# First cross attention of a four-part block rewritten: centred keys instead of normalised rows, preparation two batches ahead, weight quantisation placed between softmaxes

**Profile.** How to read it: one execution, slowest core, us unless ns; L and a number is a source line. 1 busy time by engine, 2 the same in 40 slices (tenths; PEclk the granted TensorE clock), 3 DMA queues, 4 the chain that set the end, 5 groups by cost and what they waited for, 6 DMA issues and landing times. The chain is left out here.

```text
span 919.3 us, 14368 instructions
## 1 busy us (share of the span) xinstructions
PE 674.5 (73%) x5260; PEld 374.0 (41%) x5260; DVE 703.1 (76%) x1170; ACT 598.3 (65%) x784; POOL 330.4 (36%) x353
## 2 busy tenths in 40 slices
PE   4655007676857774769989887999998477879796
PEld 2322003333323332435654555465555144545453
DVE  3886977999999999687785589476451478989884
ACT  2546428999795989378884688399554055656574
POOL 1110460343468556365283167021112013323232
PEclk9977557999797997869999998999999888989899
DMA  8710030000000000432231012022100000000001
GB/s 330 260 46 0 0 118 20 1 0 1 1 1 0 1 1 1 134 105 89 77 113 32 1 65 76 13 86 70 36 2 1 32 1 0 35 24 23 23 36 46
DMA packets 21726, 43.68 MB, mean 48 GB/s; under 512 B 3872, under 2 KB 8480, under 8 KB 20768
## 3 DMA queue, kind: packets, MB, share of 16 engines
q1 hardware_dynamic: 21664, 42.85, 13.7%
HBM read 38.61 MB, written 4.19 MB: 47 GB/s over the span
## 5 line engine op out<-in xcount | busy, mean ns | idle before, releaser
L1338 DVE TENSOR_REDUCE c_nmax<-c_s 128x1 f32<-128x384 f32 (+3 forms) x176 | 108.6, 633 | 83.6 <-PE c_s L1548 83.4
L1450 ACT ACTIVATE c_probs<-c_e 128x512 f32<-128x512 f32 (+1 forms) x176 | 94.4, 558 | 56.7 <-PE c_e L1578 55.6
L1046 PE MATMUL b_y<-w2q,b_q2T 128*128 128x512 bf16 x256 | 72.6, 438 | 53.5 <-ACT b_q2T L971 28.0
L1273 POOL TENSOR_TENSOR c_psum<-c_probs 128x1536 f32<-128x1536 f32 x16 | 55.8, 3490 | 155.7 <-ACT c_probs L1450 155.7
L1976 PE MATMUL d_gu<-gateq,d_xqT 128*128 128x352 bf16 x512 | 94.8, 336 | 13.4 <-DVE d_h L1777 12.4
L1545 PE MATMUL c_s<-c_kT,c_qaT 96*128 96x128 f16 (+3 forms) x256 | 73.8, 321 | 19.7 <-DVE c_nmax L1338 18.2
L1020 PE MATMUL b_up<-shared,b_xqT 128*128 128x512 bf16 x256 | 71.3, 404 | 2.6 <-ACT b_h L937 2.6
L1576 PE MATMUL c_e<-c_qaT,c_kT 98*128 98x512 f16 (+3 forms) x256 | 69.7, 306 | 4.1 <-ACT c_qaT L1437 3.6
L1905 ACT ACTIVATE d_sg<-d_gu,d_dq 128x352 f32<-128x352 f32 x64 | 35.3, 553 | 53.9 <-PE d_gu L1976 53.9
L1976 PEld LDWEIGHTS d_gu<-gateq,d_xqT 128*128 128x128 bf16 x512 | 49.8, 103 | 50.1 <-DVE d_h L1777 18.3
L1046 PEld LDWEIGHTS b_y<-w2q,b_q2T 128*128 128x128 bf16 x256 | 25.8, 108 | 92.2 <-issue 39.3
(11 more groups left out here) (233 smaller groups left out, 1849.4 us busy)
## 6 DMA issues: line engine op xcount, KB each, us to landing
c_stage<-in_gateT SPq DMA_DIRECT2D x16, 704.0 KB, 4.1
c_stage<-in_downT SPq DMA_DIRECT2D x6, 768.0 KB, 4.4
a_wf<-in_w1T SPq DMA_DIRECT2D x2, 2048.0 KB, 13.3
a_wf<-in_w2T SPq DMA_DIRECT2D x2, 2048.0 KB, 8.3
out<-xs SPq DMA_DIRECT2D x16, 256.0 KB, 2.0
xs<-in_x SPq DMA_DIRECT2D x1, 3072.0 KB, 14.8
xs<-in_x SPq DMA_DIRECT2D x1, 1024.0 KB, 5.3
a_ctxT<-in_ctxT SPq DMA_DIRECT2D x1, 1024.0 KB, 7.2
```

Of the source, the lines that this page charges most:

```text
L1046: last = nc.tensor.matmul(y_ps[:], q2T[:, n % 2, c, :], w2q[:, c, :], start=(c == 0), stop=(c == IC - 1))
L1273: nc.gpsimd.tensor_tensor(psum[:], region(slot, 0)[:, :, P:], region(slot, 1), ALU.add).then_inc(psum_ready, 1)
L1338: nc.vector.tensor_reduce(nmax[:, G % 2, i, n:n + heads], s_ps[u % 2][:, 0:heads * (i + 1) * P].rearrange("p (n k) -> p n k", n=heads), ax ...
L1450: nc.scalar.activation(probs[:, G % 2, at:at + width], e_ps[fill % 3][:, 0:width], ACT.Exp).then_inc(e_read, 1)
```

**Starting point.**

| | us |
|---|---|
| median of 3 runs | 921.85 (921.52 to 922.08) |
| the profiled execution, its own time | 921.24 |
| span of that execution in the trace | 919.3 |
| busy in the span: TensorE / VectorE / ScalarE / GpSimd | 674.5 / 703.1 / 598.3 / 330.4 |

**Computes.**

```python
def _L0_xattn_ref(p, k_v, W_k, b_k, ln_gamma, ln_beta):   # p is _layernorm(x), eps 1e-5
    EPS = 1e-06
    kv = k_v @ W_k.T + b_k                                # 512 keys x 128
    out = jnp.einsum('bij,bjd->bid', p, kv)
    sim = jnp.einsum('bid,bjd->bij', out, kv) * IMAGE_DIMS ** (-0.5)
    mu = jnp.mean(sim, axis=-1, keepdims=True)
    var = jnp.var(sim, axis=-1, keepdims=True)
    sim = (sim - mu) * jax.lax.rsqrt(var + EPS) * ln_gamma + ln_beta
    return jax.nn.softmax(sim, axis=-1)

x = x + jnp.tanh(g_xattn[0]) * _L0_xattn_ref(_layernorm(x), ctx_512, ...)

def weight_quant(w):      # for w1 (2048 x 512) and w2 (512 x 2048) of the next part
    scale = 1.0 / jnp.clip(jnp.mean(jnp.abs(w)), 1e-5)
    return jnp.clip(jnp.round(w * scale), -1.0, 1.0) / scale
```

**Change tried.** The keys are centred over their 512 positions (`centred`: the sum comes out of ScalarE's eviction of the keys). The mean of a row then drops out of the first product, and the mean of the similarities is zero, so TensorE turns the raw rows and VectorE neither writes normalised rows nor takes statistics of the similarities: ScalarE squares each similarity tile and sums it, and one small instruction makes the variance of two tiles, with the row's own variance in the epsilon. VectorE then makes one pass with scale and gamma out of PSUM, and one that adds beta and takes the maximum together. GpSimd's power takes two tiles at a time. Keys, rows and projections of batch b+2 are made within batch b. The two weight matrices get their scales separately, as soon as their magnitudes are complete; ScalarE scales 5 chunks and stores 3, GpSimd scales 3 and stores 5, VectorE clips all 8. Loops are written out, and the rows arrive in four transfers between those of the weights. The core of the diff; the lines taken away are those of the kernel shown above:

```diff
...
+    TOTAL, PAIRS = BATCH * TILES, BATCH * TILES // 2
+    W_CHUNKS, SIMS, SLOTS = 8, 4, 6
+    SPREAD = SEQ * EPS_SIM
...
+    prep = g["prep"]
+    gamma, beta, kvT = prep.turned[:, 0, :], prep.turned[:, 1, :], prep.xw
+    junk, junk2 = t("junk", [P, INNER], bf16), prep.xsin
     xT = t("xT", [P, CH, SEQ])
...
+    MAGNITUDES = (((), (0, 1)), ((2,), (3, 4)), ((5, 6), (7,)), ((), ()))
...
+            sp.dma_start(ident[:], a["identity"]).then_inc(ident_loaded, 16)
+            rows(0)
...
+            weights(0)
+            rows(1)
+            weights(1)
+            rows(2)
+            weights(2)
+            rows(3)
+            weights(3)
...
+            def statistics(b):
+                dve.wait_ge(rows_loaded[b], 16)
+                for n in range(b * TILES, (b + 1) * TILES):
+                    last = small.mark(nc.vector.bn_stats(bn[:, n, :], xs[:, n, :]))
+                dve.wait_ge(step, last)
+                for n in range(b * TILES, (b + 1) * TILES):
+                    last = small.mark(nc.vector.bn_aggr(mv[:, n, :], bn[:, n, :]))
+                dve.wait_ge(step, last)
+                c = slice(b * TILES, (b + 1) * TILES)
+                nc.vector.tensor_scalar(least[:, c], mv[:, c, 1], SPREAD, SPREAD * EPS_IN, ALU.mult, ALU.add).then_inc(least_ready, 1)
+            def centred(b):
+                dve.wait_ge(kvT_ready, b + 1)
+                last = small.mark(nc.vector.tensor_scalar(kmean[:, b:b + 1], ksum[:, b:b + 1], 1.0 / SEQ, None, ALU.mult))
+                dve.wait_ge(step, last)
+                if b >= 2:
+                    dve.wait_ge(sim_done, (b - 1) * TILES)
+                nc.vector.tensor_scalar(kvcT[:, b % 2, :], kvT[:], kmean[:, b:b + 1], None, ALU.subtract).then_inc(kvc_ready, 1)
+            def variances(p):
+                if not p < PAIRS:
+                    return
+                c = cols(p)
+                dve.wait_ge(squared, 2 * p + 2)
+                dve.wait_ge(least_ready, p // 2 + 1)
+                nc.vector.scalar_tensor_tensor(out=ve[:, c], in0=squares[:, c], scalar=1.0 / SEQ, in1=least[:, c],
+                                               op0=ALU.mult, op1=ALU.add).then_inc(ve_ready, 1)
+            def sloped(n):
+                dve.wait_ge(rs_ready, n // 2 + 1)
+                if n >= SLOTS:
+                    dve.wait_ge(x_ready, n - SLOTS + 1)
+                nc.vector.scalar_tensor_tensor(out=v[:, n % SLOTS, :], in0=sim[n % SIMS][:], scalar=rs[:, n:n + 1], in1=gamma,
+                                               op0=ALU.mult, op1=ALU.mult).then_inc(sim_read, 1)
+            def shifted(n):
+                dve.wait_ge(sim_read, n + 1)
+                at = v[:, n % SLOTS, :]
+                nc.vector.tensor_tensor_reduce(at, at, beta, -1.0, 3.0e38, ALU.add, ALU.min, nmax[:, n:n + 1]).then_inc(v_ready, 1)
+            def shares(p):
+                c = cols(p)
+                dve.wait_ge(exp_ready, 2 * p + 2)
+                last = small.mark(nc.vector.reciprocal(rsum[:, c], esum[:, c]))
+                dve.wait_ge(step, last)
+                last = small.mark(nc.vector.tensor_scalar(share[:, c], rsum[:, c], gate4[:, 0:1], None, ALU.mult))
+                dve.wait_ge(step, last)
+            def residual(n):
+                nc.vector.scalar_tensor_tensor(out=xs[:, n, :], in0=v[:, n % SLOTS, :], scalar=share[:, n:n + 1], in1=xs[:, n, :],
+                                               op0=ALU.mult, op1=ALU.add).then_inc(x_ready, 1)
+            def finished(p):
+                shares(p)
+                residual(2 * p)
+                residual(2 * p + 1)
...
+            def clip(k):
+                dve.wait_ge(chunk_stage[k], 1)
+                nc.vector.tensor_scalar(wf[:, k, :], wf[:, k, :], MAGIC + 1.0, MAGIC - 1.0, ALU.min, ALU.max).then_inc(chunk_stage[k], 1)
...
+            centred(0)
+            statistics(0)
...
+            for b in range(BATCH):
+                variances(2 * b)
+                if b == 0:
+                    centred(1)
+                elif b + 2 < BATCH:
+                    centred(b + 2)
+                variances(2 * b + 1)
+                if b == 0:
+                    bias_parts()
+                else:
+                    finished(2 * b - 1)
+                if b == 2:
+                    weight_scale(0)
+                for p in range(2 * b, 2 * b + 2):
+                    for n in (2 * p, 2 * p + 1):
+                        sloped(n)
+                    for n in (2 * p, 2 * p + 1):
+                        shifted(n)
+                if b == 0:
+                    centred(2)
+                if b + 1 < BATCH:
+                    statistics(b + 1)
+                if b == 3:
+                    clip(1)
+                    weight_scale(1)
+                    clip(2)
+                finished(2 * b)
+                if b == 1:
+                    weight_sum(0)
+                if b == 2:
+                    weight_sum(1)
+            clip(0)
+            clip(3)
+            finished(PAIRS - 1)
+            for k in range(4, W_CHUNKS):
+                clip(k)
...
+            def scale(k):
+                pool.wait_ge(winv_ready, k // CH + 1)
+                nc.gpsimd.tensor_scalar(wf[:, k, :], wf[:, k, :], winv[:, k // CH:k // CH + 1], MAGIC,
+                                        ALU.mult, ALU.add).then_inc(chunk_stage[k], 1)
+            def store(k):
+                pool.wait_ge(chunk_stage[k], 2)
+                nc.gpsimd.tensor_scalar(targets[k], wf[:, k, :], -MAGIC, 1.0, ALU.add, ALU.mult).then_inc(chunk_stage[k], 1)
...
+            for p in range(PAIRS):
+                pool.wait_ge(ve_ready, p + 1)
+                nc.gpsimd.tensor_tensor(rs[:, cols(p)], ve[:, cols(p)], minus_half[:, 0:2], ALU.pow).then_inc(rs_ready, 1)
+                if p == 5:
+                    scale(1)
+                    scale(2)
+            store(0)
+            store(1)
+            scale(5)
+            store(3)
+            store(4)
+            store(6)
...
+            def keys_out(b):
                 act.wait_ge(kvT_done, b + 1)
+                if b:
+                    act.wait_ge(kvc_ready, b)
+                nc.scalar.activation(kvT[:], kv_ps[:], ACT.Identity, bias=bk[:, 0:1], accum_out=ksum[:, b:b + 1]).then_inc(kvT_ready, 1)
...
+            def rows_out(b, h):
+                act.wait_ge(xT_done, 2 * b + h + 1)
+                if b and h == 0:
                     act.wait_ge(o_done, b)
+                nc.scalar.activation(xT[:, 2 * h:2 * h + 2, :], xT_ps[:], ACT.Copy).then_inc(xT_ready, 1)
...
+            def square(n):
+                act.wait_ge(sim_done, n + 1)
+                if n:
+                    act.wait_ge(squared, n)
+                nc.scalar.activation(junk2[:], sim[n % SIMS][:], ACT.Square, accum_out=squares[:, n:n + 1]).then_inc(squared, 1)
+            def exponential(n):
+                act.wait_ge(v_ready, n + 1)
+                at = v[:, n % SLOTS, :]
+                nc.scalar.activation(at, at, ACT.Exp, bias=nmax[:, n:n + 1], scale=-1.0, accum_out=esum[:, n:n + 1]).then_inc(exp_ready, 1)
...
+            def scale(k):
+                act.wait_ge(winv_ready, k // CH + 1)
+                nc.scalar.activation(wf[:, k, :], wf[:, k, :], ACT.Copy, scale=winv[:, k // CH:k // CH + 1],
+                                     bias=MAGIC).then_inc(chunk_stage[k], 1)
+            def store(k):
+                act.wait_ge(chunk_stage[k], 2)
+                nc.scalar.activation(targets[k], wf[:, k, :], ACT.Copy, bias=-MAGIC).then_inc(chunk_stage[k], 1)
+            def front_out(b):
+                keys_out(b)
+                rows_out(b, 0)
+                values_out(b)
+                rows_out(b, 1)
+                outputs_out(b)
             act.wait_ge(kv_loaded, 48)
+            front_out(0)
+            for b in range(BATCH):
+                for n in range(b * TILES, (b + 1) * TILES):
+                    square(n)
+                if b == 0:
+                    act.wait_ge(consts_loaded, 16)
+                    nc.scalar.activation(gate4[:], gate4[:], ACT.Tanh).then_inc(gates_ready, 1)
+                    front_out(1)
+                if b + 2 < BATCH:
+                    keys_out(b + 2)
+                    rows_out(b + 2, 0)
+                for k in MAGNITUDES[b][0]:
+                    magnitude(k)
+                if b == 3:
+                    scale(0)
+                    scale(3)
+                exponential(b * TILES)
+                exponential(b * TILES + 1)
+                if b + 2 < BATCH:
+                    values_out(b + 2)
+                    rows_out(b + 2, 1)
+                exponential(b * TILES + 2)
+                exponential(b * TILES + 3)
+                for k in MAGNITUDES[b][1]:
+                    magnitude(k)
+                if b + 2 < BATCH:
+                    outputs_out(b + 2)
+            scale(4)
+            store(2)
+            scale(6)
+            scale(7)
```

(219 more changed lines are left out.)

90 lines of the change are left out of this document (19 added, 71 removed).

**Predicted.** VectorE was taken to set the first part's end; similarities from near 20 us, batches of some 18 us to 93, then about 12 plus some 4 us, end it near 108.5 instead of 128.7: 901.5 us, range 891 to 912.

**Outcome.** Faster: a run takes 1.6% less time than it did.

The changed kernel takes 908.11 us (median of four, 903.19 to 909.25), the one before 921.68 us (median of four); the ratio is 0.9841 with a 95% interval of 0.9811 to 0.987. The execution with the trace took 903.19 us, span 901.4 us; it is the shortest of six, so what the traces show, 18.1 us less, is more than the 13.6 us between the medians.

What follows compares the result with a forecast made beforehand.

Steps and rivals of the forecast that it cites:

- the first part: Kernel up to the second part's start: forecast to end near 108.5 us instead of 128.7, 20 us less.
- over 30 us of work: VectorE, first part: normalised rows, similarity statistics (9.9 us and aggregates) and one pass over v (13 us saved) go.
- the two engines would be equally full: VectorE and ScalarE in the first part: ScalarE gains squares, about 14 us, and two scalings; near 75 us each.
- 3 returned: VectorE in the first part: centring and variances give it back about 3 us of work.
- The similarities start: First part, before the batches: the similarities were to start near 20 us.
- A batch: First part: each batch is a chain of steps between engines, some 18 us each.
- the last exponential: End of the batches: to end near 93 us, where VectorE ended its last softmax at 109.4 before.
- The closing stretch: Behind the last exponentials: six passes each of ScalarE and GpSimd, about 12 us, plus some 4 for GpSimd slowed beside clips.
- The parts behind: The later parts of the kernel, after the first: they should stay as they are.
- A faster kernel: Whole kernel: chances 0.95 faster, 0.02 the same, 0.03 slower.
- The way to a slower kernel: GpSimd's six closing passes take 6.9 us each, 41 us after 93; part ends at 134, whole about 927 us.

**Why the prediction held, and which of its terms were off.**

The prediction said: VectorE sets the end of the first part; the change takes over 30 us of work from it and brings ScalarE level with it; the part ends near 108.5 us, 20 us earlier; the whole takes 901.5 us, 891 to 912. Measured were 908.11 us for the whole and, in the trace, 110.8 us for the part.

- The main cause of the gain was named rightly: work taken from VectorE, which stands in the chain of each batch. VectorE worked 94.2 us in the first part and now works 69.8 us. With the pass that adds beta and takes the maximum together split in two again, VectorE worked 11.4 us more and the part ended 10.0 us later, more than half of the 18.8 us gained. With the statistics of the similarities put back on VectorE it ended 4.4 us later, ScalarE being spared its squares; with the weight quantisation placed as before, 6.0 us later. These parts act on one another and need not add up to the whole. Preparing batches ahead and the rows left without normalisation were not undone alone.
- That the two engines would be equally full held: VectorE 69.8 us, ScalarE 69.9 us, against a forecast of 75 each. For VectorE the prediction's own terms, over 30 us taken away and 3 returned, give at most 67 from 94.2, so 75 did not follow from them. The pass that adds beta and takes the maximum was put at 0.75 us a tile and takes 0.75.
- The similarities start at 19.6 us (forecast: near 20). A batch was put at 18 us and takes 17.1, and the last exponential ends at 87.8 instead of 93: this term was too dear by 5.2 us.
- The closing stretch, from there to the end of the last store, was the term mis-sized the other way. It was put at 15.5 us: six passes each of ScalarE and GpSimd, about 12 us, and some 4 us for GpSimd slowed beside VectorE, with nothing for VectorE slowed beside GpSimd. It takes 22.2 us. VectorE and GpSimd do not share there; they take turns, and their passes add up. VectorE's last two additions to x took 2.34 and 2.45 us instead of 0.75, two of its clips 2.91 instead of 1.21, and five of GpSimd's six passes 2.32 to 2.80 where a store alone took 1.89. An estimate from these prices: six passes of GpSimd at 1.89 us, with two additions (1.4 us), four clips (4.8 us) and a small product (0.2 us) of VectorE, make 17.8 us in a row; from GpSimd's first store at 92.5 us to the end of its last at 109.8 us it is 17.3 us. With three stores moved from GpSimd to ScalarE, the two additions took 1.42 us together and the part ended at 106.4 instead of 110.8 us.
- The Trainium skill, page "SBUF — State Buffer", section "Who interferes with whom", says that the port pair which VectorE and GpSimd share is an exclusive lock, held for a whole instruction by whoever issues first, where VectorE's instruction is in a two-port mode or has two inputs in SBUF. The trace agrees to about 0.15 us: a clip ended at 104.06 us, and the store issued during it, 1.89 us alone, ended 1.75 us later, at 105.81 us.
- That the two errors nearly cancel is luck: the last store ends at 110.0 us where the forecast, counted in the same way, had 108.5. (110.8 us is the start of the next part's first VectorE instruction, 0.8 us behind it.) The parts behind took 790.6 and 791.2 us in the two traces, against 789.7 before, so in the trace the forecast is missed by 1.7 us. The median of 908.1 us lies 4.9 us above that execution; no execution above 904.3 us has a trace, so where those lose is open.
- A faster kernel was given a chance of 0.95. It is faster by 1.6% (1.3 to 1.9%), clear of zero; counted as "the same" below 2%, it is the outcome that was given 0.02. The forecast itself was 2.2% less, so near such a line that 0.95 was too sure.
- The way to a slower kernel, GpSimd's closing passes at 6.9 us each, did not come: they took 1.9 to 2.8 us. In the kernel before, VectorE's eight clips stood back to back (9.16 us for all eight) and GpSimd alone lost; now VectorE's passes stand apart, and the two engines lose by turns.

**What to carry to other kernels.**

An engine that idles a third of the time can still set the pace: when each batch is a chain from engine to engine, price a pass by whether it stands between two steps of the chain, not by the engine's idle time; here 10.0 of 11.4 us of added work showed in the end of the part. And before giving GpSimd whole passes over SBUF beside VectorE, add the two engines' times up as if they were one: here that gives 17.8 us where 17.3 us were measured. ScalarE, idle until then, took three of the same stores without slowing VectorE, and the part ended 4.4 us earlier.

**What the hardware showed unexpectedly.**

Small instructions are shut out as well: VectorE's product over 128x2 elements took 1.67 us beside a store of GpSimd and 0.23 us otherwise. Passes that read PSUM and one tile of SBUF were not held up: the pass with scale and gamma at 71.16 us took 0.70 us a tile while GpSimd scaled a chunk (until 72.98 us). Of the passes that add beta and take the maximum, with both inputs in SBUF, two beside GpSimd's scalings took 1.37 and 1.04 us instead of 0.68:

```profile
68.11 4.87 POOL L563 TENSOR_SCALAR a_wf<-a_wf,a_winv 128x2048 f32<-128x2048 f32 x2 [1.39 <-DVE a_winv L507]
...
69.25 1.37 DVE L468 CUSTOM_DVE_ANT_0 a_v<-a_v,c_turned 128x512 f32<-128x512 f32 x1
...
71.16 1.40 DVE L462 SCALAR_TENSOR_TENSOR a_v<-a_sim,a_rs,c_turned 128x512 f32<-128x512 f32 x2
...
72.49 1.04 DVE L468 CUSTOM_DVE_ANT_0 a_v<-a_v,c_turned 128x512 f32<-128x512 f32 x1
```
